# Indirect gathers with an explicit bound in a register, on a recommendation tower (1 core)

## The chip, the core and the metric

The kernel runs on one core of a Trainium2 chip. The metric is the device time of one execution in microseconds (us), lower is better. The kernel before took 438.8 us (median of 3 runs, 436.66 to 439.22). All data are float32 at the boundary.

## The reference, cut to what matters

```python
# ids (2048, 32) int32; 32 tables of 1000 to 125000 rows x 128, float32
e = jnp.stack([tbl_f[ids[:, f]] for f in range(32)], axis=1)    # (2048, 32, 128)
dot = jnp.einsum('bnd,bmd->bnm', e, e)
z = dot[:, iu, ju]                       # the 496 pairs above the diagonal
h = jnp.concatenate([z, dense_ctx], axis=1)                     # (2048, 512)
h = jnp.maximum(h @ W_top1 + b_top1, 0.0)                       # 512 x 512
h = jnp.maximum(h @ W_top2 + b_top2, 0.0)                       # 512 x 256
y = h @ W_top3                                                  # (2048, 1)
```

## The kernel before, in words

The batch of 2048 is cut into 8 blocks of 256 samples; a block has two halves of 128 samples, one sample a partition. The 32 embeddings of a sample come in two ways.

- **12 looked-up features** (`LOOKED`, tables of 1000 or 1250 rows). Their tables lie on chip, split into a high and a low part. VectorE writes one-hot columns (L376 in the first block, L379 after it), and TensorE multiplies them with the table parts (L611). Six pairs of features make a block.
- **20 gathered features** (`GATHERED`). GpSimd (POOL) issues one indirect DMA for each feature and half (L314): 128 rows of 512 bytes, one a partition, at row numbers that stand in `rows_all`. So a block has 40 gathers and the kernel 320. Four of them fill one of five slots of `gathered` (a group; 5 groups a half, 80 in all). TensorE turns the four tiles of a group (L624), ScalarE copies the result to `embT` (L487).

The row numbers are made once, at the start, by VectorE in `tile_rows` (L325 to L331): negative ids are wrapped, and the last instruction (L331) takes the maximum with 0 and the minimum with the number of rows less 1. So every row number that a gather reads lies inside its table. The first 64 columns (block 0) are made first, the other 448 later; POOL waits for each (`index_step`, L303 and L306).

TensorE then computes the 32 x 32 dot products of each sample (L640), ScalarE and VectorE each copy half of them to `dots_sb`, and DMAs of the SP and ACT queues take them through DRAM (`spread`) into `pairs`, the layout that the first layer reads. The three layers of a block (L653, L660, L668) run one block behind its embeddings. TensorE's order is written out by hand: `first_part(k)` and the loop over k at L727 (blocks 1 to 6), in which the lookups of block k+1, the turns and dot products of block k and the layers of block k-1 follow each other in pieces.

What links POOL to the rest are two semaphores. Before the first gather of group n, POOL waits at L311 until `turned` has reached n - 4, so that the slot is free again; it can be up to five groups ahead of TensorE. Before it turns group n, TensorE waits for `got` of its slot (L620), which every gather raises by 16 when it has landed. POOL has no other work than the gathers: all 320 are written out one after the other, without a loop on the engine. The waits ahead of a group are carried by its first gather.

After the last turn (block 7, second half, group 79) come its dot products, their way through DRAM, and the layers of the last 128 samples (L772 on).

Of the kernel before, what the change touches and what calls it, by code (L numbers as in the profile page):

```python
# [103 lines left out]
def turn_no(k, h, g):  # L104
    return GROUPS * (BLOCK_TILES * k + h) + g


def half_no(k, h):
    return BLOCK_TILES * k + h


def build(nc, ids, lookup_ids, lookup_counts, row_counts, first_rows, select, tables, dense, eye, w1, b1, w2, b2, w3, out):
    with ExitStack() as ctx:
# [187 lines left out]
        @block.gpsimd  # L301
        def _(pool):
            pool.wait_ge(index_step, 3)  # L303
            for k in range(BLOCKS):
                if k == 1:
                    pool.wait_ge(index_step, 6)  # L306
                for h in range(BLOCK_TILES):
                    for g in range(GROUPS):
                        n = turn_no(k, h, g)
                        if n >= SLOTS:  # L310
                            pool.wait_ge(turned, n - SLOTS + 1)  # L311
                        for j in range(GROUP):
                            f = GATHERED[GROUP * g + j]
                            nc.gpsimd.indirect_dma_start(  # L314
                                out=gathered[:, n % SLOTS, j, :], out_offset=None, in_=tables[f],
                                in_offset=bass.IndirectOffsetOnAxis(
                                    ap=rows_all[:, half_no(k, h), f:f + 1], axis=0),
                            ).then_inc(got[n % SLOTS], DMA)

        @block.vector  # L320
# [541 lines left out]
```

## Time and profile before

| What | us |
|---|---|
| median of 3 runs (lowest, highest) | 438.8 (436.66, 439.22) |
| the profiled execution's own time | 440.58 |
| its span, first to last instruction | 438.8 |
| TensorE (PE) busy | 402.5 (92%) |
| GpSimd (POOL) busy | 306.2 (70%) |
| VectorE (DVE) busy | 282.2 (64%) |
| ScalarE (ACT) busy | 124.2 (28%) |
| mean granted TensorE clock | 0.984 of full speed |

The profile is of one execution. A busy share counts what an engine's records cover; for a gather on POOL it is the time in which the descriptors are made, and the transfer itself comes after it. Register, branch and semaphore instructions of an engine's sequencer are not counted as busy; where they have a record it stands under the engine's name with a q (POOLq, PEldq). Times inside the trace are from the start of the span. The execution's own time is 1.8 us longer than the span.

### The profile page before, as it was taken

What the parts mean: (1) busy time and instruction counts of PE and PEld (TensorE: products, weight loads), DVE (VectorE), ACT (ScalarE), POOL (GpSimd) and SP (SyncE); (2) the same over time, 40 slices, a digit from 0 to 9 for tenths busy, and PEclk for the clock granted to TensorE, in tenths of its full rate; (3) what the DMA queues carried; (4) which work ended last, traced back from release to release, by engine and by line L of the source; (5) the groups of instructions that cost most, each with busy time, mean ns of one, the idle gap of its engine ahead of it and who ended that gap; (6) DMA issues with size and microseconds to landing.
All of it is one profiled execution on the core that took longest, in us unless ns stands there. A gap on an engine that the chain in (4) does not pass through costs nothing.

```text
span 438.8 us, 15233 instructions
## 1 busy us (share of the span) xinstructions
PE 402.5 (92%) x6556; PEld 366.8 (84%) x6556; DVE 282.2 (64%) x896; ACT 124.2 (28%) x256; POOL 306.2 (70%) x324
## 2 busy tenths in 40 slices
PE   2587989999999999999999999999999999999877
PEld 1576879888988899898998899888998889888667
DVE  3998759893389753993569842994559932980021
ACT  2554322222232322222332223213322232223201
POOL 4777777777777777777777777777777777777100
PEclk9998899999999999999999999999999999999998
DMA  8999732632336332542326331462316332342320
GB/s 200 215 215 229 231 106 58 157 115 57 103 82 155 90 102 52 135 137 54 102 56 179 90 101 53 113 147 64 102 48 185 90 87 68 98 104 57 91 75 2
DMA packets 27858, 48.32 MB, mean 110 GB/s; under 512 B 8392, under 2 KB 16904, under 8 KB 27696
## 3 DMA queue, kind: packets, MB, share of 16 engines
q1 hardware_dynamic: 12712, 24.47, 20.7%
q0 software_dynamic: 10240, 20.99, 19.0%
q10 hardware_dynamic: 4872, 2.42, 2.6%
q8 instruction: 20, 0.33, 0.3%
q14 instruction: 14, 0.11, 0.1%
HBM read 39.40 MB, written 8.58 MB: 109 GB/s over the span
## 4 chain that ended last, share of the span: by engine, by line
PE 65%; DVE 26%; DMA 5%; issue 1%; ACT 1%; ACTq 1%; SPq 0%
PE looked L611 27%; DVE onehot L379 21%; PE hidden L653 12%; PE dots L640 12%; PE trans L624 6%; PE hidden L660 6%; DMA place<-tbl 2%; DVE low L351 2%; PE hidden L668 2%; DMA first_rows_sb<-first_rows 2%; DVE dots_sb L387 1%; DVE onehot L376 1%; PE looked L772 1%; DMA spread<-dots_sb 1%; DMA pairs<-spread 1%
## 5 line engine op out<-in xcount | busy, mean ns | idle before, releaser
L314 POOL DMA_INDIRECT gathered<-tbl,rows_all x320 | 306.0, 956 | 102.0 <-issue 94.8
L611 PE MATMUL looked<-onehot,high 125*128 125x256 f32 x816 | 211.9, 297 | 17.2 <-DVE onehot L379 6.9
L379 DVE TENSOR_SCALAR_CACHE_REDUCE onehot<-row_sb 125x512 fp32r<-125x512 f16 (+1 forms) x364 | 219.6, 670 | 0.6
L611 PE MATMUL looked<-onehot,low 125*128 125x256 f32 x816 | 202.9, 286 | 0.0
L611 PEld LDWEIGHTS looked<-onehot,high 125*128 125x128 f32 x816 | 158.8, 195 | 26.1 <-DVE onehot L379 12.9
L611 PEld LDWEIGHTS looked<-onehot,low 125*128 125x128 f32 x816 | 159.4, 195 | 0.0
L495 ACT COPY embT<-looked 128x256 f32<-128x256 f32 x96 | 33.0, 393 | 164.7 <-PE looked L611 161.0
L640 PEld LDWEIGHTS dots<-embT 128*32 128x32 f32 x4096 | 46.1, 111 | 17.4 <-issue 10.4
L487 ACT COPY embT<-trans 128x512 f32<-128x512 f32 x80 | 47.2, 590 | 42.1 <-PE trans L624 39.8
L653 PE MATMUL hidden<-pairs,place 128*128 128x256 f32 (+1 forms) x256 | 58.5, 373 | 0.0
L640 PE MATMUL dots<-embT 128*32 128x32 f32 x4096 | 54.4, 201 | 3.3 <-issue 2.2
L387 DVE COPY dots_sb<-dots 128x512 f32<-128x512 f32 x16 | 11.1, 692 | 71.6 <-PE dots L640 71.6
L624 PE MATMUL trans<-eye_sb,gathered 128*128 128x128 f32 x320 | 49.5, 277 | 4.1 <-ACT embT L487 2.4
L653 PEld LDWEIGHTS hidden<-pairs,place 128*128 128x128 f32 x256 | 44.8, 194 | 4.7
L624 PEld LDWEIGHTS trans<-eye_sb,gathered 128*128 128x128 f32 x320 | 37.0, 143 | 7.9 <-issue 5.2
L392 DVE COPY y_sb<-hidden 128x2 f32<-128x2 f32 (+1 forms) x9 | 1.4, 160 | 59.8 <-PE hidden L668 55.5
L379 DVE DVE_READ_ACCUMULATOR onehot<-row_sb 125x1 f32 x364 | 30.1, 83 | 0.0
L660 PE MATMUL hidden<-place 128*128 128x256 f32 (+1 forms) x128 | 28.7, 368 | 0.4 <-DVE place L395 0.4
L660 PEld LDWEIGHTS hidden<-place 128*128 128x128 f32 x128 | 22.1, 190 | 2.8 <-DVE place L395 0.6
L509 ACT ACTIVATE place<-hidden,b_sb 128x256 f32<-128x256 f32 x28 | 13.3, 474 | 37.4 <-PE hidden L653 37.4
L376 DVE TENSOR_SCALAR onehot<-row_sb 125x512 fp32r<-125x512 f16 (+1 forms) x52 | 18.4, 425 | 0.0
L351 DVE TENSOR_TENSOR low<-place,high 125x256 fp32r<-125x256 f32 x39 | 13.7, 418 | 2.3 <-ACT high L480 2.3
(51 smaller groups left out, 93.8 us busy)
## 6 DMA issues: line engine op xcount, KB each, us to landing
spread<-dots_sb SPq DMA_DIRECT2D x62, 128.0 KB
row_sb<-lookup_rows SPq DMA_DIRECT2D x14, 384.0 KB, 5.2
gathered<-tbl,rows_all POOLq DMA_INDIRECT x320, 2.5
place<-tbl SPq DMA_DIRECT2D x6, 448.0 KB
pairs<-spread SPq DMA_DIRECT2D x14, 128.0 KB
pairs<-spread ACTq DMA_DIRECT2D x14, 128.0 KB
place<-tbl SPq DMA_DIRECT2D x3, 560.0 KB
place<-w SPq DMA_DIRECT2D x1, 1024.0 KB
```

The costliest lines, as they stand in the source:

```text
L314: nc.gpsimd.indirect_dma_start(out=gathered[:, n % SLOTS, j, :], out_offset=None, in_=tables[f], in_offset=bass.IndirectOffsetOnAxis(ap=ro ...
L351: inst = nc.vector.tensor_tensor(low[0:RP, part], raw[j][:, c0 * P:(c0 + 2) * P], high[0:RP, part].bitcast(F32), ALU.subtract)
L376: inst = nc.vector.tensor_scalar(ones, rows, float(c), None, ALU.is_equal)
L379: inst = nc.vector.tensor_scalar(ones, rows, float(c), None, ALU.is_equal, ALU.add, accum_out=marks[0:RP, mark:mark + 1])
L387: nc.vector.tensor_copy(dots_sb[:, :, QT // 2:QT], dots[:, QT // 2:QT, :].rearrange("p t m -> p m t")).then_inc(moved_dve, 1)
L487: nc.scalar.copy(embT[:, HALVES[h], GROUP * g:GROUP * (g + 1)], trans[:].rearrange("p f b -> p b f")).then_inc(trans_free, 1)
L495: inst = nc.scalar.copy(embT[:, HALVES[h], NG + 2 * i:NG + 2 * i + 2], looked[i % BANKS][:, :, HALVES[h]].rearrange("p f b -> p b f"))
L611: inst = nc.tensor.matmul(looked[i % BANKS][:, j - 2 * i, :], part[0:RP, cols], onehot[0:RP, place, j - 2 * i, :], start=(c == 0 and j == ...
L624: inst = nc.tensor.transpose(trans[:, j, :], gathered[:, n % SLOTS, j, :], eye_sb[:])
L640: inst = nc.tensor.matmul(dots[32 * s:32 * s + 32, t, :], e, e, start=True, stop=True)
L653: inst = nc.tensor.matmul(hidden[c % 2][:, cols], w1_sb[:, r, c * P:(c + 1) * P], operand(r, quads), start=(r == 0), stop=(r == PLANES - 1))
L660: inst = nc.tensor.matmul(hidden[c % 2][:, cols], w2_sb[:, r, c * P:(c + 1) * P], h1T[:, r, cols], start=(r == 0), stop=(r == C1 - 1))
```

## The change

Each of the 320 gathers gets `bounds_check`, the number of rows of its table less 1, and `oob_is_err=False`. The bound is no constant of the gather but is read from a register: the built program holds one more instruction ahead of every gather, a register move of that constant on POOL, 320 in all. Where a gather carried a wait (the first of a group), the wait now stands on the register move. A row number above the bound is left out and nothing is reported; before, the gather named no bound, with the flag that reports an error set. The order of all other instructions on all engines is the same, and so are the transfers, their sizes, queues and semaphores.

```diff
                             nc.gpsimd.indirect_dma_start(
                                 out=gathered[:, n % SLOTS, j, :], out_offset=None, in_=tables[f],
                                 in_offset=bass.IndirectOffsetOnAxis(
                                     ap=rows_all[:, half_no(k, h), f:f + 1], axis=0),
+                                bounds_check=tables[f].shape[0] - 1, oob_is_err=False,
                             ).then_inc(got[n % SLOTS], DMA)
```

## Rows read from the trace of the kernel before

**Rows 1.** The page, part 1: busy time (share of the span) and instructions.

```profile
PE 402.5 (92%) x6556; PEld 366.8 (84%) x6556; DVE 282.2 (64%) x896; ACT 124.2 (28%) x256; POOL 306.2 (70%) x324
```

**Rows 2.** Groups by line: busy us, mean ns of one, idle before and its releasers.

```profile
L314 POOL DMA_INDIRECT gathered<-tbl,rows_all x320 | 306.0, 956 | 102.0 <-issue 94.8 <-DVE rows_all L331 4.8 <-PE trans L624 2.4
```

**Rows 3.** The chain that ended last: the same piece in each block (start, us).

```profile
91.97 3.13 PE looked L611 x24
...
141.99 3.14 PE looked L611 x24
...
392.06 3.13 PE looked L611 x24
...
415.09 1.94 PE dots L640 x128
```

**Rows 4.** Busy time in one block's stretch: us, PE, PEld, DVE, ACT, POOL, clock, DMA.

```profile
142.00:192.00 50.00, 48.82 (x813) 44.47 (x813) 33.94 (x111) 13.70 (x30) 37.81 (x41) 1.00 0.37 100
```

**Rows 5.** Timeline of POOL: start, us, instruction, idle before and releaser.

```profile
5.22 1.08 POOL L314 DMA_INDIRECT gathered<-tbl,rows_all  x1 [4.77 <-DVE rows_all L331]
...
44.28 1.15 POOL L314 DMA_INDIRECT gathered<-tbl,rows_all  x1 [0.30 <-issue]
...
157.38 0.94 POOL L314 DMA_INDIRECT gathered<-tbl,rows_all  x1 [0.30 <-issue]
...
173.60 0.94 POOL L314 DMA_INDIRECT gathered<-tbl,rows_all  x1 [0.30 <-issue]
174.85 1.03 POOL L314 DMA_INDIRECT gathered<-tbl,rows_all  x1 [0.30 <-issue]
176.19 0.94 POOL L314 DMA_INDIRECT gathered<-tbl,rows_all  x1 [0.30 <-issue]
...
407.46 0.95 POOL L314 DMA_INDIRECT gathered<-tbl,rows_all  x1 [0.30 <-issue]
```

**Rows 6.** Instructions on the tile gathered: duration min/median/max ns; who waited; landing of DMAs.

```profile
L314 POOL DMA_INDIRECT gathered<-tbl,rows_all x320: 940/944/1287, 5.2 to 407.5; - x160
...
who waited for it (us, times):
  ACT embT L487: 39.8, 20
  POOL gathered L314: 2.4, 8
...
DMA to landing us min/median/max: 2.4/2.5/8.3
```

**Rows 7.** Timeline of TensorE's weight loads: turns of groups 29, 78 and 79.

```profile
164.81 0.57 PEld L624 LDWEIGHTS trans<-eye_sb,gathered 128*128 128x128 f32 x4
...
409.87 0.42 PEld L624 LDWEIGHTS trans<-eye_sb,gathered 128*128 128x128 f32 x4 [0.97 <-issue]
...
413.62 0.51 PEld L624 LDWEIGHTS trans<-eye_sb,gathered 128*128 128x128 f32 x4
```

**Rows 8.** Sequencer records on POOL (lines 311 and 113): duration ns, start us.

```profile
L311 POOLq EVENT_SEMAPHORE  x1: 17/17/17, 55.5 to 55.5; - x1
...
L113 POOLq DRAIN  x1: 14119/14119/14119, 397.4 to 397.4; - x1
```

**Rows 9.** Sequencer records on TensorE's sequencer, line 727, the loop's registers.

```profile
L727 PEldq ALU_OP  x6: 32/32/32, 128.1 to 378.2; - x6
...
L727 PEldq MOVE  x1: 33/33/33, 78.1 to 78.1; - x1
```

**Rows 10.** Timeline of VectorE: the two places named in the prediction.

```profile
4.72 0.22 DVE L331 SCALAR_TENSOR_TENSOR rows_all<-pairs,counts_sb 128x64 int32<-128x64 f32 x1
...
174.65 0.75 DVE L360 TENSOR_SCALAR row_sb<-row_sb,first_rows_sb 128x768 f16<-128x768 f16 x2
```

## The prediction

> **What bounds the kernel now.** I read the busy shares first, then the chain that ended last, then POOL's and TensorE's timelines side by side. The shares [rows 1] put TensorE at 92% and POOL at 70%, and POOL's share misleads. Its group [rows 2] has 306.0 us busy and 102.0 us idle before the gathers, and 94.8 of that is "issue": the gap that every gather has in front of it. The timeline [rows 5] shows what this means. A plain gather is 0.94 us long and starts 0.30 us after the end of the one before it, so POOL starts one every 1.25 us (1.248 with the median of 944 ns [rows 6]), from 5.22 us to the last at 407.46 without a pause. POOL is full, though no more than three quarters of its time is counted as busy.
>
> The chain [rows 3] meets the same piece of TensorE work at 91.97, 141.99 and 392.06: seven pieces, 50.0 us apart. A block's 40 gathers need 40 x 1.248 = 49.9 us. Once in a block a gather takes 1.03 instead of 0.94 (the one at 174.85 [rows 5]), where VectorE runs the instruction at L360 [rows 10]; with these 0.09 POOL's block is 50.0 us too. So two engines run at one period, and what matters is who waits for whom. TensorE is busy for 48.8 of a block's 50.0 us [rows 4], and the chain goes through it and the one-hots of VectorE, not through POOL. The last gather starts at 407.46 and lands 2.5 us later by the median [rows 6], at about 410.0. TensorE turns its group at 413.62 [rows 7], 3.7 us after that. In the middle, group 29's last gather starts at 157.38 and lands at about 159.9, and its turn comes at 164.81: 4.9 us of slack. On the other side POOL waited for a free slot only as long as its usual gap (2.4 us in 8 places, 0.30 each [rows 2, 6]). So neither waits for the other. TensorE with its feeders sets the period, POOL keeps up by 3.7 us at the end, and that reserve is all that stands between a slower gather and the end of the kernel.
>
> **The change part by part.** It changes nothing but POOL's 320 gathers. Call d what each adds to the 1.248 us. POOL's last gather then lands 320 x d later, the first 3.7 us of this are covered, and what is over shifts the last turn and, with it, the unhidden tail behind (from 415.09 to the end at 438.8 [rows 3]). So the loss is 320 x d - 3.7 us, zero below d = 3.7 / 320 = 0.012 us. One per cent, 4.4 us, which is about what a measurement of this kernel can tell from no change, is reached at d = 8.1 / 320 = 0.025 us. Earlier groups are less strict: group 29 has 4.9 us for 120 gathers, 0.041 us each.
>
> *The register move.* One more instruction of POOL's sequencer per gather. Taken by itself, a move on TensorE's sequencer has a record of 33 ns and a register sum 32 [rows 9], and the one wait with a record of its own on POOL 17 ns [rows 8]. Where do they go? The records of POOL's sequencer answer it. Its closing DRAIN has its start at 397.4 us [rows 8], while the last gather starts at 407.46: the sequencer had handed out the remaining gathers 10 us, or eight gathers, before the engine came to the last. At 55.5 us it likewise stood at the wait ahead of block 1's first gather, which the engine started three gathers later. So 33 ns lie beside an engine that has microseconds of work queued, and they cost nothing. Without that lead the price would be between 320 x 0.017 - 3.7 = 1.7 us and 320 x 0.033 - 3.7 = 6.9 us; at the far end, where each gather waits through a second gap of 0.30 us, 320 x 0.30 - 3.7 = 92 us. Below nothing it can't be, since an instruction is only added. I take zero.
>
> The Trainium skill ("DMA: Bandwidth & Descriptors", section "Anatomy of one DMA — SWDGE (gpsimd) path") gives about 50 ns for the sequencer's dispatch. Charged in line for every added instruction, that would be an estimate of 320 x 0.05 - 3.7 = 12 us. The DRAIN's row speaks against charging it in line, and I don't.
>
> *The wait that now stands on the move.* Behind it in POOL's queue is its own group, and before it stood on that group's first gather, so the same work is held. The slot is free before the gather is due in all but the first blocks. At the start, the row numbers are ready at 4.94 us (4.72 + 0.22 [rows 10]) and the first gather begins at 5.22; the move may put some 0.03 us between. Its group isn't on the chain, so this costs nothing at the end.
>
> *The bound itself.* This is the unknown. POOL makes the descriptors of 128 rows in 0.944 us, 7.4 ns a row number. If it compares each against a limit in both forms, d is 0. If the old form didn't compare at all, the new one does more work per row number. The trace has only the old form. Nearest rows: the same instruction at 0.94 in the quiet stretches, at 1.03 once a block, at 1.08 for the first, at 1.15 in block 0 [rows 5]. Those are other causes, but they are the sizes by which this instruction is known to vary. Above I bound d by 0.14 us (1.08 less 0.94). Below zero is possible, if the form that reports errors had work of its own; it gains nothing, because TensorE doesn't wait for gathers. No row number is over its bound (L331 sees to that), so no transfer goes away and DMA traffic stays. Between 0 and 0.14 I take 0: it is the plain row, and the most frequent. That the new form costs more is the strongest rival.
>
> *Sum.* The profiled execution: 440.6 + 0 + 0 + 0 = 440.6. It lies 1.8 us over the median of the runs, 438.8, so for the median I forecast 439.0, the 0.2 being a rounding up for the one-sided risks.
>
> **The rivals.**
>
> A. *The sequencer's lead is lost.* If a gather reads its register only when it runs, the next move must wait for it, and each gather pays the move in the gap. Against it: nothing in the trace; for it: no gather here reads a register. Price 1.7 to 6.9 us, middle 4.3, so 443; with a full second gap 531.
>
> B. *The comparison makes the gather longer (slower than before).* One mechanism: POOL's work per row number grows, the 3.7 us are used up, and POOL becomes the engine that sets the block. It decides from d = 0.012 us on. At d = 0.09 (the 1.03 row) it is 320 x 0.09 - 3.7 = 25.1 us, so 464; at 0.14, 41.1 us, so 480. For it: POOL has no pause in 400 us, so that any work added shows. Against it: such a comparison is small beside 7.4 ns.
>
> C. *A branch for every row number.* If the bounded form tests and jumps per row number, the work could double: 320 x 0.944 - 3.7 = 298 us, so 737. The even 940 to 947 ns of nearly all gathers say only that the present form has no such unevenness. The Trainium skill ("GPSIMD Engine Reference", section "3.1 Elementwise — side-by-side cycle accounting") puts data-dependent branching at about 12 cycles an element; for 128 row numbers at its 1.2 GHz that is an estimate of 1.28 us a gather, which would make some 845 us. The trace doesn't show the bounded form, so it neither agrees nor disagrees.
>
> D. *POOL does set the period, and the new form is shorter.* The two periods agree to 0.02 us a block, which is odd for strangers. Then a gain is bounded by TensorE's idle time, 50.00 - 48.82 = 1.18 us a block, over seven blocks 8.3 us: 430.5. Against it: 3.7 and 4.9 us of slack at the turns.
>
> **How the numbers follow.** Forecast (d under 0.012 us) 0.46; A 0.10; B 0.37; C 0.04; D 0.03. B is that high because the price of the bound rests on no row. Same within 1% is the forecast and the cheap end of A, 0.49; faster by over 1% is D, 0.03; slower by over 1% is B, C and the rest of A, 0.48. Runs of before spread from 436.7 to 439.2, so the forecast's own range is 436 to 443. The whole range goes from 435 to 480: up to B's upper end, leaving out C, D, A with a full gap, and a B beyond d = 0.14.
>
> **What would show it.** Right: gathers start every 1.25 us as before, the last near 407.5 us, POOL's DRAIN still starts some 10 us ahead of it, blocks 50.0 us apart. Right on the register move but wrong on the bound: the gap stays 0.30 us and the duration of a gather grows; the last start moves by 320 x d and TensorE's turns show idle time ahead of them. Wrong on the register move: the duration stays at 0.94, the gap grows, and the DRAIN starts close to the last gather. Wrong on who sets the period: a gather that is shorter and blocks under 50.0 us. The forecast is wrong altogether if the median is above 443.4 or below 434.4.

## The result, and the profile after

| | before | after |
|---|---|---|
| median (4 runs each) | 439.01 | 454.58 |
| lowest, highest | 436.66, 439.51 | 453.19, 459.29 |
| profiled execution, its span | 440.58, 438.8 | 459.29, 457.4 |

The ratio of after to before, estimated from all runs and not from the two medians, is 1.039, with an interval from 1.035 to 1.044: the change makes the kernel slower by 15 to 19 us. The forecast was no change, 439.0; 454.58 lies outside the forecast's own range (436 to 443) and above the 443.4 that the prediction named as its limit, though inside the whole range of 435 to 480. What came is rival B: the bound makes each gather longer, and POOL becomes the engine that sets the block.

Note the profiled execution first. At 459.29 it is the longest of the four of after; the other three have spans of 451.4, 451.7 and 453.7 us. So its middle can be read as it stands, its last 35 us only with care.

Busy shares, groups, queue and chain of the page of after answer to [rows 1, 2]:

```profile
span 457.4 us, 15553 instructions
...
PE 405.5 (89%) x6556; PEld 365.3 (80%) x6556; DVE 281.8 (62%) x896; ACT 124.2 (27%) x256; POOL 323.4 (71%) x324
...
q0 software_dynamic: 10240, 20.99, 18.9%
...
L314 POOL DMA_INDIRECT gathered<-tbl,rows_all x320 | 323.2, 1010 | 102.7 <-issue 92.0
...
L625 PE MATMUL trans<-eye_sb,gathered 128*128 128x128 f32 x320 | 50.7, 281 | 17.8 <-DMA gathered<-tbl,rows_all 15.9
```

POOL's busy time rose by 17.2 us (306.2 to 323.4), and its idle time by 0.7 (102.0 to 102.7). TensorE's matmuls rose by 3 us only, and its turns now stand idle for gathers for 15.9 us. POOL's share hardly moved (70% to 71%), as the span grew with it. The share would never have shown who is full.

The instructions of the gathers' line and the closing DRAIN, in after (behind the edit, a line of after has a number one higher than in before; duration ns min/median/max, first to last start):

```profile
L314 POOLq MOVE  x320: 29/29/35, 5.0 to 410.2; - x160
L314 POOL DMA_INDIRECT gathered<-tbl,rows_all x320: 992/997/1271, 5.9 to 425.3; - x160
...
L113 POOLq DRAIN  x1: 18386/18386/18386, 410.7 to 410.7; - x1
```

Against [rows 6] the median went from 944 to 997 ns, so d = 0.053 us. The register moves have records of their own, 29 ns each. The last move stands at 410.2 and the DRAIN at 410.7, while the last gather starts at 425.3: the sequencer is 15 us, some 11 gathers, ahead. Before it was 10 us ahead [rows 8].

POOL's timeline in after (start, us, instruction, idle before):

```profile
161.16 0.99 POOL L314 DMA_INDIRECT gathered<-tbl,rows_all  x1 [0.30 <-issue]
162.46 0.99 POOL L314 DMA_INDIRECT gathered<-tbl,rows_all  x1 [0.30 <-issue]
163.75 0.99 POOL L314 DMA_INDIRECT gathered<-tbl,rows_all  x1 [0.30 <-issue]
...
425.32 1.00 POOL L314 DMA_INDIRECT gathered<-tbl,rows_all  x1 [0.30 <-issue]
```

The gap is the same 0.30 us as in [rows 5]; only the instruction is longer, and a gather starts every 1.30 us in place of 1.25. The last one starts 17.9 us later than before, of which 0.7 stood already at the first (5.88 against 5.22).

The chain that ended last, the same piece as in [rows 3]:

```profile
88.85 3.13 PE looked L612 x24
...
141.40 3.14 PE looked L612 x24
...
193.75 3.13 PE looked L612 x24
...
350.84 3.13 PE looked L612 x24
```

From 141.40 to 350.84 are four blocks of 52.36 us, where they were 50.0 (the first piece, to 141.40, is 52.55). Forty gathers at 1.302 make 52.1, and one held by VectorE adds 0.1. And this is where the waits stand, on TensorE's timeline in after:

```profile
162.29 0.60 PE L625 MATMUL trans<-eye_sb,gathered 128*128 128x128 f32 x4
162.73 1.89 PE L661 MATMUL hidden<-place 128*128 128x256 f32 x8
166.42 0.65 PE L625 MATMUL trans<-eye_sb,gathered 128*128 128x128 f32 x4 [1.79 <-DMA gathered<-tbl,rows_all]
...
425.39 1.12 PE L625 MATMUL trans<-eye_sb,gathered 128*128 128x128 f32 x4 [5.00 <-DMA gathered<-tbl,rows_all]
```

The one at 166.42 is the turn of group 29, the last group of block 2, for which the prediction counted 4.9 us of slack. It now waits 1.79 us, and such a wait recurs once a block: TensorE is about 2 us ahead by the end of each block and gives it back there. The 5.00 us at 425.39 is another thing. That gather started at 420.12 and landed 5.2 us later instead of the usual 2.5, in this execution. What followed is in the windows of after (length, PE, PEld, DVE, ACT, POOL, granted clock, DMA share, GB/s):

```profile
420.00:424.00 4.00, 0.40 (x4) 0.16 (x2) 0.00 (x0) 1.02 (x2) 2.99 (x3) 1.00 0.61 175
424.00:428.00 4.00, 2.60 (x8) 2.27 (x9) 0.00 (x0) 0.58 (x1) 2.00 (x2) 0.52 0.41 101
428.00:432.00 4.00, 3.44 (x12) 2.53 (x11) 0.00 (x0) 0.47 (x1) 0.00 (x0) 0.50 0.09 16
432.00:436.00 4.00, 3.28 (x135) 2.84 (x135) 0.16 (x1) 0.59 (x1) 0.00 (x0) 0.50 0.00 0
```

TensorE stood idle for nearly all of 420 to 424, and from about 424 to 436 its granted clock was 0.50, the 1.2 GHz level. That late landing and the clock behind it are a likely reason why this execution is longer than the other three; those have no trace, and their mean clocks (0.985 to 0.989) are not full either.

### The profile page after: what moved, and what is told of

Same layout as the page of the kernel before. It is cut to its first block, busy times and chain, and to the rows that moved or that the text cites. A ratio compares the mean times of both kernels' runs of the same rounds, so it can differ in the third digit from the quotient of the medians.

```text
span 457.4 us, 15553 instructions
## 1 busy us (share of the span) xinstructions
PE 405.5 (89%) x6556; PEld 365.3 (80%) x6556; DVE 281.8 (62%) x896; ACT 124.2 (27%) x256; POOL 323.4 (71%) x324
## 3 DMA queue, kind: packets, MB, share of 16 engines
q0 software_dynamic: 10240, 20.99, 18.9%
## 4 chain that ended last, share of the span: by engine, by line
PE 53%; DVE 26%; DMA 7%; issue 6%; POOL 6%; ACTq 0%; POOLq 0%; ACT 0%
PE looked L612 23%; DVE onehot L380 17%; PE dots L641 11%; PE hidden L654 10%; POOL gathered L314 6%; PE trans L625 5%; DMA gathered<-tbl,rows_all 4%; DVE low L352 4%; DVE onehot L377 3%; PE hidden L669 2%; DMA first_rows_sb<-first_rows 1%; DVE dots_sb L388 1%; PE looked L773 1%; PE hidden L661 1%; DMA spread<-dots_sb 1%
## 5 line engine op out<-in xcount | busy, mean ns | idle before, releaser
L314 POOL DMA_INDIRECT gathered<-tbl,rows_all x320 | 323.2, 1010 | 102.7 <-issue 92.0
L612 PE MATMUL looked<-onehot,high 125*128 125x256 f32 x816 | 209.3, 295 | 19.3 <-DVE onehot L380 7.6
L612 PE MATMUL looked<-onehot,low 125*128 125x256 f32 x816 | 200.4, 284 | 0.0
L612 PEld LDWEIGHTS looked<-onehot,high 125*128 125x128 f32 x816 | 156.7, 192 | 29.5 <-DVE onehot L380 13.6
L612 PEld LDWEIGHTS looked<-onehot,low 125*128 125x128 f32 x816 | 157.2, 193 | 0.0
L625 PE MATMUL trans<-eye_sb,gathered 128*128 128x128 f32 x320 | 50.7, 281 | 17.8 <-DMA gathered<-tbl,rows_all 15.9
L641 PEld LDWEIGHTS dots<-embT 128*32 128x32 f32 x4096 | 45.1, 111 | 18.1 <-issue 10.4
L625 PEld LDWEIGHTS trans<-eye_sb,gathered 128*128 128x128 f32 x320 | 37.2, 145 | 23.2 <-issue 15.9
L661 PE MATMUL hidden<-place 128*128 128x256 f32 (+1 forms) x128 | 30.4, 384 | 0.4 <-DVE place L396 0.4
L661 PEld LDWEIGHTS hidden<-place 128*128 128x128 f32 x128 | 23.2, 200 | 3.2 <-DVE place L396 0.6
L510 ACT ACTIVATE place<-hidden,b_sb 128x256 f32<-128x256 f32 x28 | 13.3, 474 | 38.7 <-PE hidden L654 38.7
```

The lines of the kernel that those rows point to most:

```text
L314: nc.gpsimd.indirect_dma_start(out=gathered[:, n % SLOTS, j, :], out_offset=None, in_=tables[f], in_offset=bass.IndirectOffsetOnAxis(ap=ro ...
L612: inst = nc.tensor.matmul(looked[i % BANKS][:, j - 2 * i, :], part[0:RP, cols], onehot[0:RP, place, j - 2 * i, :], start=(c == 0 and j == ...
L625: inst = nc.tensor.transpose(trans[:, j, :], gathered[:, n % SLOTS, j, :], eye_sb[:])
L641: inst = nc.tensor.matmul(dots[32 * s:32 * s + 32, t, :], e, e, start=True, stop=True)
L661: inst = nc.tensor.matmul(hidden[c % 2][:, cols], w2_sb[:, r, c * P:(c + 1) * P], h1T[:, r, cols], start=(r == 0), stop=(r == C1 - 1))
```

## The experiments

Times are medians in us, each beside the median of before on the same chip (437.4 to 438.2); ratios have 95% intervals. The theory: the bound itself costs POOL 53 ns a gather. Its rivals: the register instruction costs it, the cleared error flag does, or POOL isn't the cause at all.

**One register instruction, no bound.** Before, with one register operation on POOL ahead of every gather (sums and ORs in turn, so that none can be dropped). Only the last gather reads the register, as a bound far above any row number.

```diff
+            bound = ctx.enter_context(nc.gpsimd.register("bound"))
             pool.wait_ge(index_step, 3)
+            nc.gpsimd.reg_load(bound, rows_all[0:1, 0, 0:1])
...
+                            if j % 2:
+                                nc.gpsimd.reg_add(bound, bound, 400)
+                            else:
+                                nc.gpsimd.reg_alu(bound, bound, 1, ALU.bitwise_or)
```

> The kernel before with one register instruction of POOL's sequencer ahead of each of the 320 gathers (an addition or an OR on one register, since a move that nothing reads is dropped when the program is built); only the very last gather has a bound, that register, which is then far above any row number. Theory 1 (the comparison with the bound costs the time): gathers stay at 0.944 us and 1.248 us apart, 439 us, no change. Theory 2 (the register instruction costs the time): gathers 0.997 us long or a gap of 0.36 us, 454 us.

Measured: 438.38 against 437.42, ratio 1.003 (0.9995 to 1.006). The instructions of this kernel's gather lines (ns, first to last start):

```profile
L317 POOLq ALU_OP  x160: 35/35/35, 6.0 to 396.6; - x160
L319 POOLq ALU_OP  x160: 35/35/45, 5.3 to 396.1; - x160
L320 POOL DMA_INDIRECT gathered<-tbl,rows_all x320: 940/944/1285, 6.2 to 408.8; - x160
L113 POOLq DRAIN  x1: 15285/15285/15285, 397.2 to 397.2; - x1
```

All 320 register operations are there, 35 ns each, 11.2 us in sum. The gathers keep their 944 ns and the last starts at 408.8, 12 us behind the DRAIN. The first gather starts 1 us later, behind the load of the register; that may be the 1 us between the medians, though medians move by as much. The sequencer's work is hidden. As 319 of these gathers don't read the register, this kernel tests the price of the instruction and not rival A, a gather that must read its register first.

**The bound with the error flag set.** After, with the flag as it was before.

```diff
-                                bounds_check=tables[f].shape[0] - 1, oob_is_err=False,
+                                bounds_check=tables[f].shape[0] - 1, oob_is_err=True,
```

> The changed kernel with the flag that reports an error set: bound and register move as in the change. Theory 1: as the change, gathers of 0.997 us, 454 us. Theory 2: also 454 us. Theory 3 (the flag makes the difference): 0.944 us and 439 us.

Measured: 458.97, ratio 1.049 (1.044 to 1.054). Its gathers:

```profile
L314 POOL DMA_INDIRECT gathered<-tbl,rows_all x320: 1006/1010/1302, 6.0 to 428.7; - x160
```

66 ns more than before in place of 53. Times 320 that is 21.1 us; the ratio gives 21.3. It isn't clearing the flag that costs; with a bound, the set flag costs 13 ns more.

**The cleared flag without a bound.** Before, with the flag alone.

```diff
+                                oob_is_err=False,
```

> The kernel before with the flag alone cleared: no bound, no register. Theories 1 and 2: 0.944 us a gather, 439 us. Theory 3 (the flag): 0.997 us, 454 us.

Measured: 436.90 against 437.42, ratio 1.000 (0.997 to 1.003). Its gathers:

```profile
L314 POOL DMA_INDIRECT gathered<-tbl,rows_all x320: 940/944/1290, 4.8 to 407.6; - x160
```

Its timeline, with the last gather and the turn that needs it:

```profile
407.65 0.94 POOL L314 DMA_INDIRECT gathered<-tbl,rows_all  x1 [0.31 <-issue]
...
412.02 0.66 PE L625 MATMUL trans<-eye_sb,gathered 128*128 128x128 f32 x4 [0.47 <-DMA gathered<-tbl,rows_all]
```

The flag costs nothing. The second reading is the more important one. This program differs from before by nothing that shows, its last gather starts 0.2 us later than before's, and yet its last turn *waits* 0.47 us for it. The reserve of 3.7 us is not there. (In the kernel with the register operations the last turn waits too, 0.2 us.) Its chain has the piece of [rows 3] so:

```profile
89.19 3.13 PE looked L612 x24
...
389.72 3.13 PE looked L612 x24
```

Before's had it at 91.97 and 392.06, 2.8 and 2.3 us later. ScalarE and VectorE in block 0 say where that began. First before:

```profile
35.86 1.26 ACT L480 CAST high<-place 125x1280 fp32r<-125x1280 f32 x1 [3.09 <-DMA place<-tbl]
37.15 1.77 DVE L351 TENSOR_TENSOR low<-place,high 125x256 fp32r<-125x256 f32 x5 [1.93 <-ACT high L480]
```

and then the flag kernel, where the same cast starts 2.8 us earlier:

```profile
33.05 1.27 ACT L481 CAST high<-place 125x1280 fp32r<-125x1280 f32 x1 [2.17 <-DMA place<-tbl]
```

The cast waits for a piece of a table to arrive by DMA, and VectorE waits for the cast. The windows of before show what TensorE did then:

```profile
38.00:40.00 2.00, 0.63 (x4) 0.42 (x4) 2.00 (x7) 0.67 (x2) 1.70 (x2) 0.88 1.03 221
40.00:42.00 2.00, 1.53 (x7) 1.56 (x8) 2.00 (x7) 0.74 (x1) 1.39 (x3) 0.50 0.97 230
42.00:44.00 2.00, 2.00 (x11) 2.00 (x11) 1.82 (x6) 1.11 (x1) 1.67 (x2) 0.50 0.71 242
44.00:46.00 2.00, 2.00 (x12) 2.00 (x11) 1.81 (x6) 1.19 (x4) 1.41 (x2) 0.50 0.16 43
```

In before's profiled execution TensorE was busy for a third of 38 to 40 us, and from 40 to 46 its granted clock was 0.50, the 1.2 GHz level; in the flag kernel's execution it was 1.00 all through 40 to 80. The late table piece came first: TensorE's third turn was already 1.9 us behind the flag kernel's (38.29 against 36.42) while the clock was still full. By the fifth it was 2.8 us behind (52.66 against 49.91). How much of this the slow clock added isn't separated by any run. POOL went on. So POOL had a lead over TensorE that belonged to one execution.

**The bounds held in three registers, set once.** After, with 3 moves in place of 320.

```diff
+            bounds = {n: nc.gpsimd.to_reg(n - 1) for n in sorted({tables[f].shape[0] for f in GATHERED})}
             pool.wait_ge(index_step, 3)
...
-                                bounds_check=tables[f].shape[0] - 1, oob_is_err=False,
+                                bounds_check=bounds[tables[f].shape[0]], oob_is_err=False,
```

> The changed kernel with its bounds in three registers that are set once at the start, 3 moves in place of 320; all gathers keep their bound. Theory 1: as the change, 0.997 us a gather, gap 0.30, 454 us. Theory 2: 0.944 us, 439 us.

Measured: 453.52, ratio 1.039 (1.034 to 1.044), as after. Its gathers:

```profile
L315 POOL DMA_INDIRECT gathered<-tbl,rows_all x320: 992/997/1278, 5.3 to 424.7; - x160
```

The wait of the turns (us, times, longest):

```profile
PE trans L626 <- DMA gathered<-tbl,rows_all: 12.3, 8, 1.9
```

The page's chain, by engine:

```profile
POOL 51%; issue 17%; PE 15%; DVE 12%; DMA 4%; ACTq 0%; POOLq 0%; ACT 0%
```

Without the moves the gather still takes 997 ns. The wait is back on the group's first gather. By that the first and the last gather both start 0.6 us earlier than in after (5.3 and 424.7 against 5.9 and 425.3), which is less than the medians can tell. This execution had nearly full clock (0.996) and a span of 449.9, and here the chain runs along POOL's gathers for half of the span, with their gaps (issue) for another sixth. Against the span of the flag kernel, 435.0 at clock 1.0, the loss is 14.9 us; the same sum with a reserve of 1.4 us (below) is 320 x 0.053 - 1.4 = 15.6. The other three executions of this kernel had clocks of 0.981 to 0.985 and spans of 451.0 to 454.0, so a microsecond or more of the difference of medians may be clock.

What the runs don't separate is the comparison from the reading of the register: every bounded gather does both.

**Half and a quarter of the gathers bounded.** After, with the bound on two of a group's four gathers, and on one.

```diff
-                                bounds_check=tables[f].shape[0] - 1, oob_is_err=False,
+                                **(dict(bounds_check=tables[f].shape[0] - 1, oob_is_err=False) if j % 2 == 0 else {}),
```

(and with `j == 0` for the quarter.)

> The bound on every second gather only (160 of 320). Theory 1 with POOL as the engine that sets the block once it is slower (each bounded gather 0.053 us longer): 160 x 0.053 = 8.5 us less a reserve of 0 to 2 us, so 444 to 446 where before is 437.4. Rival 4 (the loss isn't the sum of the gathers' added time but something that any bounded gather brings, such as late landings): 450 us or more.

> The bound on the first gather of each group only (80 of 320). Theory 1: 80 x 0.053 = 4.2 us less a reserve of 0 to 2 us, so 439.5 to 441.5 where before is 437.4. Rival 4: 450 us or more. If the reserve were 3.7 us, as in the profiled run of before: 438.

| bounded gathers | times 0.053 us | measured ratio | in us | block, us |
|---|---|---|---|---|
| 0 (flag alone) | 0 | 1.000 (0.997 to 1.003) | 0 | 50.0 |
| 80 | 4.2 | 1.007 (1.003 to 1.011) | 3.0 | 50.6 |
| 160 | 8.5 | 1.018 (1.014 to 1.023) | 8.1 | 51.3 |
| 320 (three registers) | 17.0 | 1.039 (1.034 to 1.044) | 17.0 | 52.4 |
| 320, flag set (66 ns) | 21.1 | 1.049 (1.044 to 1.054) | 21.3 | - |

(The last row takes 66 ns each.) The loss follows the number of gathers by 53 ns each. A reserve of 3.7 us would have left 0.5 us for the quarter and 4.8 for the half; both intervals lie above that (1.4 and 6.1 us at their lower ends). A reserve of 0 and one of 1.4 both lie within all of them.

With a quarter bounded, though, TensorE's trace has a wait for a gather at the last turn only, 0.7 us. Its blocks are 50.6 us long, as POOL's are (40 x 1.248 + 10 x 0.053 + 0.1 = 50.55), without such a wait in them. By what way POOL's pace reaches TensorE there isn't shown.

**Is it POOL, and could POOL have given a gain?** Before and after, with only three gathers a group from the sixth group on (245 in all); the fourth tile of a group keeps old rows. TensorE's wait on `got` counts three gathers a group there.

```diff
-                        for j in range(GROUP):
+                        for j in range(GROUP if n < SLOTS else GROUP - 1):
```

> The kernel before with three gathers in a group in place of four from the sixth group on (245 gathers); the fourth tile of a slot keeps the rows of the first five groups, so a quarter of the gathering is left out, while TensorE does the same work. If TensorE with its feeders sets the period before: 50.0 us a block as before, 435 to 437.4 us in all. If POOL sets it: blocks toward TensorE's own busy time of 48.8 us, 429 to 431 us in all.

> The changed kernel with the same quarter of the gathering left out: 240 gathers of 0.997 us need 313 us of POOL, far below TensorE's time. Theory 1 with POOL as the pacer of the changed kernel: the whole loss goes, same time as the kernel before with the same quarter left out, within 0.5%. Rival 4: a loss of 5 us or more against it stays.

Measured: 433.93 for before with three (ratio 0.990, 0.988 to 0.992), 438.78 for after with three (1.003, 1.001 to 1.006). The first lies between the two times that were expected (435 to 437.4 and 429 to 431). POOL's longest waits and two pieces of the chain, in before with three:

```profile
POOL gathered L314 <- PE trans L624: 91.2, 39, 4.3
...
138.65 3.13 PE looked L611 x24
...
387.89 3.14 PE looked L611 x24
```

and in after with three:

```profile
POOL gathered L314 <- PE trans L625: 82.9, 47, 4.1
...
138.15 3.13 PE looked L612 x24
...
390.42 3.13 PE looked L612 x24
```

Where POOL has room, it waits for TensorE (91 and 83 us), and most of the loss is gone: against its partner with three, 4.9 us are left of some 17. That supports that the greater part of the price is paid through POOL's throughput, but the expectation, the same time within 0.5%, was missed: 4.9 us are 1.1%. Two things did not come out so neatly. Before gains 4.3 us when POOL gets room, with blocks of 49.85 us (five from 138.65 to 387.89) in place of 50.0. Seven blocks by 0.17 are 1.2 of the 4.3 us. Part of the rest goes with the clock: four of the five executions of before with three had a mean clock of 1.0 (spans 431.9 to 432.1), and none of the 14 of before beside them had; the one at 0.992 had a span of 434.6, against 435.0 to 437.1 for before at that clock. And after with three is 4.9 us above before with three, with blocks of 50.45, though POOL waits in both. That is taken up below.

**Half the row numbers.** Before and after, with gathers of 64 rows from the sixth group on (the other 64 partitions keep old rows).

```diff
-                                out=gathered[:, n % SLOTS, j, :], out_offset=None, in_=tables[f],
+                                out=gathered[0:(P if n < SLOTS else P // 2), n % SLOTS, j, :], out_offset=None, in_=tables[f],
...
-                                    ap=rows_all[:, half_no(k, h), f:f + 1], axis=0),
+                                    ap=rows_all[0:(P if n < SLOTS else P // 2), half_no(k, h), f:f + 1], axis=0),
```

> The kernel before with gathers of 64 rows in place of 128 from the sixth group on (the other 64 partitions keep the rows of the first five groups, so half of the gathering is left out). It is the partner of the next run. If the 0.944 us are mostly per row number, a gather takes about half, 0.5 us, and POOL is far from setting the period: 429 to 435 us. If they are mostly fixed, near 0.94 us and 437.

> The same with the change's bound. The bound's price by row number: 0.053 us for 128 rows becomes 0.027 us for 64. By gather: it stays 0.053 us. By groups of 16 row numbers handled at once it also halves. The time: if the loss goes through POOL's pace alone, the same as its partner within 0.5%, since POOL has room; if the 4.9 us between the two kernels with three gathers a group have a cause of their own in the bounded form, 2 us or more stay.

Measured: 436.81 plain (ratio 1.000, 0.996 to 1.004) and 435.90 with the bound (0.996, 0.993 to 0.999). The gathers, plain:

```profile
L314 POOL DMA_INDIRECT gathered<-tbl,rows_all x320: 892/900/1229, 5.4 to 400.5; - x160
```

and with the bound:

```profile
L314 POOL DMA_INDIRECT gathered<-tbl,rows_all x320: 932/938/1255, 5.9 to 407.4; - x160
```

The bound costs 38 ns for 64 row numbers and 53 for 128, so 64 lie between the 27 and the 53 that were expected. If it grows evenly between (two lengths can't test that), this is 0.23 ns a row number on 23 ns that come with the instruction. No branch for every row number is to be seen in that. And a bounded gather of 0.938 us, shorter than before's 0.944, loses nothing: a bound whose time POOL has room for costs the kernel nothing.

**Rows that are really left out.** After, with half the bound from the sixth group on, so that about half of the rows lie beyond it.

```diff
-                                bounds_check=tables[f].shape[0] - 1, oob_is_err=False,
+                                bounds_check=(tables[f].shape[0] - 1 if n < SLOTS else tables[f].shape[0] // 2 - 1), oob_is_err=False,
```

> The changed kernel with the bound at half of each table from the sixth group on, so that about half of the row numbers lie over it and their rows are left out (those partitions keep older rows). If a row left out costs as much as one kept: 0.997 us a gather, 454 us, and about 15.5 MB instead of 21.0 MB or less by the queue of the gathers (half of 20.99 MB after the first five groups is 11.1 MB). If leaving out needs work of its own, as a branch would: gathers uneven and longer than 1.00 us.

Measured: one execution of 456.17. The gathers' queue on the page (packets, MB, share):

```profile
q0 software_dynamic: 10240, 11.25, 11.0%
```

and the gathers:

```profile
L314 POOL DMA_INDIRECT gathered<-tbl,rows_all x320: 992/1000/1322, 6.1 to 425.2; - x160
```

The bytes fall from 20.99 to 11.25 MB, the packets stay at 10240, and POOL's time stays: a row that is left out costs POOL what a kept one costs. There is no gain from this form even where it does leave out.

## Why the prediction was wrong, and where it was right

**The step that failed: "Between 0 and 0.14 I take 0".** The bound costs 0.053 us a gather of 128 rows. This lay inside the bounds of the prediction, between the two nearest rows it named (0.94 and 1.03), and four times above the 0.012 from which the prediction said that it decides. The reason given for 0, that it was "the plain row, and the most frequent", was no evidence: every row of before has the form without a bound, so their number says nothing on the other. Its sum per row number, 7.4 ns, took all of the 0.944 us as work on row numbers, where most of it comes with the instruction, and against 7.4 ns a comparison looked small. What the row could have told is how thin the reserve was beside it. Three kernels separate the parts: the register instruction alone 0, the flag alone 0, the bound with three moves in all the full 53 ns and the full loss.

**A term that was mis-sized: the reserve, "the first 3.7 us of this are covered".** Two other executions show 0 to 1.4 us. In the flag kernel the last gather starts at 407.65 and would land at 410.15 with the 2.5 us of [rows 6], TensorE would have come to its turn at 411.55 (412.02 less the wait of 0.47), so 1.4; the gather did land late, and nothing was left. In the kernel with the register operations, whose last gather starts 1.2 us later, the turn waits 0.2. The other 2.3 us came from block 0 of the one execution that was read, where a table piece arrived late and TensorE's clock then fell. The trace of before showed both, and the prediction did not look at them. With 1.4 in place of 3.7, and d = 0.053, the sum is 439.0 + 17.0 - 1.4 = 454.6, beside a median of 454.58; the agreement to the decimal is chance, since medians move by a microsecond.

**Rival B's mechanism held; its price was too high.** It had the place (the gather's duration, not its gap), the law (320 x d less a reserve) and the sign in the profile (idle time ahead of the turns, the last start moved by 320 x d: 17.0 of the 17.9 us). At d = 0.053 it gave 13.3 us; the loss is 15.6 by the medians. The price it named was 0.09 to 0.14. Its "work per row number" is about 30 of the 53 ns, if the bound's time grows evenly with their number.

**The register move costs nothing: held.** The DRAIN's reading was the one to go by; 320 operations of 35 ns changed nothing that the interval can tell from the later start. The Trainium skill ("DMA: Bandwidth & Descriptors", section "Anatomy of one DMA — SWDGE (gpsimd) path") puts the sequencer's dispatch near 50 ns; charged in line that would be an estimate of 16 us for 320 added instructions. The kernel with the register operations shows 1. So whatever a dispatch takes, here it lies under the engine's 1.25 us.

**The wait on the move costs nothing: held to within a microsecond.** With three registers the wait is on the gather again, and the time is that of after within the noise. But the first gather starts 0.93 us after the row numbers are ready in after, and 0.28 us in before and with three registers, so the prediction's 0.03 us at the start was too little. As POOL has no pause behind it, the 0.6 us are still there at the last gather (425.3 against 424.7).

**Rival C, a branch for every row number: out.** 0.23 ns a row number. The Trainium skill ("GPSIMD Engine Reference", section "3.1 Elementwise — side-by-side cycle accounting") has about 12 cycles an element for data-dependent branching; this comparison isn't of that kind, by the two lengths measured.

**Rival A and the rest of "who sets the period".** A is out by after itself, where every gather reads a register: the gap stays 0.30 us, and the DRAIN starts 15 us ahead of the last gather. D was rightly doubted as to the gain, but its observation was sound: two periods that agree to 0.02 us were odd. The slack at the turns, taken as a proof against it, was mostly the lead from this execution's block 0. Whether POOL holds TensorE's block in before stays open: the block is 49.85 us when POOL has room and 50.0 when POOL is full, but TensorE never waits for a gather in before's trace and only at the last turn in the flag kernel's. What differs is the time of the dot products, 6.64 us a block with room and 6.8 in before.

**What stays open.** With three gathers a group, the bounded kernel is 4.9 us slower by the medians. At a mean clock of 1.0 the spans are 431.9 to 432.1 against 434.7 to 436.7. In the two traces 3.6 us stand in the six blocks (50.45 against 49.85 each), though the two profiled executions end alike, at 434.6 and 434.7: in the one of before with three, the granted clock was 0.87 from 400 to 425 us. POOL waits for TensorE in both, so its throughput isn't it. Part of the longer block is in TensorE's dot products. Their 512 matmuls of one block, for before with three, after with three, and two blocks of the kernel with 64 rows and no bound (window, length, PE, PEld, DVE, ACT, clock, DMA share, GB/s):

```profile
188.49:238.32 49.83, 6.64 (x512) 5.59 (x512) 1.38 (x2) 1.17 (x2) 1.00 0.32 87
```

```profile
188.57:239.00 50.43, 6.89 (x512) 5.70 (x512) 1.38 (x2) 1.17 (x2) 1.00 0.32 86
```

```profile
140.16:190.98 50.82, 7.24 (x512) 5.92 (x512) 1.38 (x2) 1.17 (x2) 1.00 0.28 74
...
241.02:290.90 49.88, 6.67 (x512) 5.62 (x512) 1.38 (x2) 1.17 (x2) 1.00 0.28 74
```

So a block can be 50.8 us with no bound, and in one and the same execution 49.9 later, with dot products of 7.24 and 6.67 us; with 64 rows and the bound, five blocks in a row are 49.8. The longer block doesn't belong to the bounded gather as such. What lengthens the dot products no run here shows; that it is how they fall in time beside the gathers is a guess.

## What to carry to other kernels

An engine whose next instruction always starts the same gap after the last is full, whatever its busy share says, and then every nanosecond added to its instruction is multiplied by their number; here 53 ns by 320. A reserve of a few microseconds is to be taken from more than one execution, and from one without a late load or a slow clock, before anything is hidden in it. Where row numbers are already clamped, leave the bound out; where it is needed, the flag that reports errors makes it dearer, and the move that fills its register costs nothing.

## What the runs showed of the hardware

- A gather of 64 rows takes POOL 0.900 us and one of 128 rows 0.944: by these two, nearly all of it comes with the instruction, and 0.7 ns with a row number.
- The error flag costs nothing without a bound (0.944 us either way) and 13 ns with one (1.010 against 0.997).
- Rows left out keep their packets: 10240 in either case, with 11.25 MB in place of 20.99.
- With 320 gathers of 128 rows, POOL's sequencer is 10 to 15 us ahead of the engine at the end: 10 in before, 12.5 in the flag kernel with gathers as long, 14.6 in after (DRAIN at 410.7, last gather at 425.3). In before and the flag kernel the DRAIN starts within 0.1 us of the end of group 74's turn (397.4 and 395.1), the one that frees the last group's slot, so there the lead is set by TensorE's turns.
